# Landing buffers per step, gathers without staging, and a last half step in 19 vectors and then 8

## The chip, the cores and the metric

The kernel runs on one core of one Trainium2 chip. The metric is the device time of an execution in microseconds, from the first to the last activity; a profiled execution also has a span, which is the time from its first to its last recorded instruction. TensorE (PE) does the matrix products, VectorE (DVE) and ScalarE (ACT) the copies and element-wise work, GpSimd (POOL) and SyncE (SP) issue transfers here, and so does ACT.

## The reference

It is the forward pass of a recommendation model over 2048 samples, all in float32. There are 26 embedding tables of 12500 rows of 64 values; each sample takes one row of each table, and a bottom network turns 13 dense features into a 27th vector of 64.

```
x = relu(dense @ Wb0 + bb0)            # 13 -> 512
x = relu(x @ Wb1 + bb1)                # 512 -> 256
d = relu(x @ Wb2 + bb2)                # 256 -> 64
sp = emb[arange(26)[None, :], sparse_idx]        # 2048 x 26 x 64
T = concatenate([sp, d[:, None, :]], axis=1)     # 27 vectors a sample
Z = einsum('bnd,bmd->bnm', T, T)
inter = Z[:, li, lj]                   # 351 pairs below the diagonal
h = relu(concatenate([d, inter]) @ Wt0 + bt0)    # 415 -> 512
h = relu(h @ Wt1 + bt1)                # 512 -> 256
p = sigmoid(h @ Wt2 + bt2)             # 256 -> 1
```

## The kernel before

The 2048 samples are done in 8 steps of 256. A step has two halves, called h or u, of 128 samples each. The five engines run their own instruction lists and meet at semaphores.

**Rows come in on three queues.** POOL gathers 25 of the 26 tables (`gather`, line 307): one indirect transfer brings 128 rows of one table for one half into `rows[:, t, h]`, so a step has 50 gathers, in seven runs of up to four tables (`RUNS`). The indices for a step stand in `idx_step`; DVE copies them there from `idx_row` in two parts (`stage_head`, `stage_rest`, line 652), after the rows of the step before have landed, and `begin` makes POOL wait for that copy and for PE having turned the rows that are to be overwritten. The first 7 steps are a loop over 50 gathers; the last step is written out, first all of half 0, then all of half 1. The 26th table is fetched one row at a time: SP (line 277) issues 128 transfers of 256 bytes a step for half 0, ACT (line 634) the same for half 1, from addresses that each reads into registers 32 at a time. They land in `fetched`, which has two sides used in turn, and so SP and ACT wait for DVE (`move_fetched`, line 696), which copies a side into `rows`.

**A step on the engines.** PE turns each run of rows (`turn`, line 365: up to four transposes into one of two PSUM banks), and DVE spreads the turned values into `vecs_st` and `vecs_mv` (`spread`, line 702: one copy and two half copies). PE multiplies the vectors of each sample with each other (`gram`, line 397), DVE transposes the products back (`turn_gram`) and packs the 351 pairs (`pack`), PE turns them into features (`turn_feat`, line 429), and the top network follows: `top_0` (lines 440 and 446), `top_1` (lines 467 and 477), `logit`. The top network of a step is run between the turns of the next one (`land`).

**The last step** treats its halves one after the other, with copies shared by DVE and ACT: `turn_last` (line 381), `spread_last` (lines 569 and 707), `gram_last(h)` (line 419: 128 products on one half of the partitions), then `turn_gram`, `pack`, `turn_feat`, `move_feat` and the top network for that half. Each engine's order is written out in its `last_step`. For half 1, all seven runs must be in before `gram_last(1)` starts; then follow the transposes, three feature turns, 16 products of `top_0` of two records each with its dense part, `top_1_sum`, `logit`, the sigmoid and the store of the result.

Before the steps, weights are loaded on SP's and ACT's queues, and the bottom network runs in chunks of 512 samples, the last two of them between the first step's turns. DVE waits for all weights of the top network (`top_loaded`) before its first step.

Of the kernel before, what the change touches and what calls it, by code (L numbers as in the profile page):

```python
# [30 lines left out]
ALU = mybir.AluOpType  # L31
# [5 lines left out]
P = 128  # L37
# [46 lines left out]

def top_row_order():
# [13 lines left out]
def build(nc, x, idx, fetch_idx, emb, wb0, bb0, wb1, bb1, wb2, bb2, wt0, wt1, bt1, wt2, bt2, out):  # L99
# [3 lines left out]
    with ExitStack() as ctx:  # L103
# [6 lines left out]
        def sem(name):  # L110
# [6 lines left out]
        wt0_sb = sb("wt0_sb", [P, PAIR_TILES + 1, T0])  # L117
        wt1_sb = sb("wt1_sb", [P, T0 // P, T1])
# [10 lines left out]
        idx_raw = sb("idx_raw", [P, STEPS * STEP_COLS], I32)  # L129
        idx_neg = sb("idx_neg", [P, STEPS * STEP_COLS], I32)  # L130
        idx_base = sb("idx_base", [P, STEPS * STEP_COLS], I32)
        idx_row = sb("idx_row", [P, STEPS * STEP_COLS], I32)
        idx_step = sb("idx_step", [P, STEP_COLS], I32)
# [4 lines left out]
        fetched = sb("fetched", [P, 2, 2 * DIM])  # L138
# [11 lines left out]
        feat_t = sb("feat_t", [PAIR_ROWS, 2, PAIR_TILES, P])  # L150
        ht0_t = sb("ht0_t", [P, T0 // P, P])
# [20 lines left out]
        head_staged = sem("head_staged")  # L172
        rest_staged = sem("rest_staged")
        gathers_begun = sem("gathers_begun")
        rows_landed = [sem(f"rows_landed{r}") for r in range(NR)]
        rows_landed_last = [[sem(f"rows_landed_last{h}_{r}") for r in range(NR)] for h in range(2)]
        rows_turned = sem("rows_turned")
        fetch_idx_loaded = sem("fetch_idx_loaded")
        fetch_done = sem("fetch_done")
        fetch_landed = [[[sem(f"fetch_landed{h}_{side}_{q}") for q in range(PARTS // 2)] for side in range(2)]  # L180
                        for h in range(2)]
# [37 lines left out]

        def turned_rows(r):  # L220
# [12 lines left out]
        def turned_half(h, r):  # L233

            first, n = RUNS[r]
            part = slice(DIM * h, DIM * (h + 1))
            return (vecs_st[part, :, first:first + n].rearrange("p c t -> p t c"),
                    ps_turn[(h * NR + r) % 2][part, 0:n, :])

        def load_places(engine, h, q, i):  # L240

            _, places = nc.values_load_multi_w_load_instructions(
                fetch_at[h * PARTS + q:h * PARTS + q + 1, bass.ds(i * PART, PART)], engines=(engine,),
# [4 lines left out]
        def landing(side, h, p):  # L248
            return fetched[p:p + 1, side, h * DIM:(h + 1) * DIM].bitcast(U8)

        def unrolled_pairs(u):

            return (feat[:, u, :].rearrange("p (e i) -> p e i", e=DELTAS),
                    bass.AP(gram_s[u], SLOTS, [[WRAP * SLOTS, P], [SLOTS, DELTAS], [SLOTS + 1, VECS]]))

# [655 lines left out]
```

## Time and profile before

| what | value |
|---|---|
| median of 3 runs | 532.41 us (531.70 to 534.49) |
| the profiled execution | 532.94 us |
| its span | 530.9 us |
| mean granted clock of TensorE | 0.72 of full speed |
| busy: POOL, PE, DVE, ACT | 379.9, 307.7, 245.5, 13.8 us |
| transferred | 16.88 MB in 19968 packets |

The busy times are sums over stages with different limits, so the table says which engine has the most to do and not what sets the end. For that, one reads the chain of waits from the end backwards, and then the timeline of the engines that the chain passes through. Matrix products in float32 stand in the trace as two records each, transposes as one. "PEclk" is the granted clock of TensorE as a share of full speed: 1.00 is 2.4 GHz and 0.50 is 1.2 GHz. "DMA to landing" of a gather counts from its start on POOL to the semaphore that its rows raise.

### The profile page before, as it was taken

The numbers are of one execution on the slowest core, as the hardware profiler recorded it, in microseconds if no ns is written. First come the engines' busy times: TensorE is split into PE (matmuls) and PEld (weight loads), VectorE is DVE, ScalarE is ACT, GpSimd is POOL, SyncE is SP. The second block draws the span as 40 slices with busy tenths as digits, with TensorE's granted clock in tenths as the row PEclk, the third lists the DMA queues.
The fourth block names the chain that finished last, engine by engine and source line by source line (L and its number), as shares of the span: only waits on it lengthen the run. The fifth ranks groups of instructions, "written<-read, shape, count | busy, mean of one in ns | idle before, by whom it ended". The sixth has DMA issues, their size and how long they took to land.

```text
span 530.9 us, 12271 instructions
## 1 busy us (share of the span) xinstructions
PE 307.7 (58%) x3370; PEld 228.0 (43%) x3370; DVE 245.5 (46%) x375; ACT 13.8 (3%) x23; POOL 379.9 (72%) x406
## 2 busy tenths in 40 slices
PE   3799983774372732637436274366245744489776
PEld 1233432762262621626225252365124632377665
DVE  5435766644463344545246352376254732532220
ACT  1000000000000000000000000000000000021201
POOL 5777777777777777777777777777777777777710
PEclk9998895776667655777557775669567776579587
DMA  6445424444344433443344442444334443333310
GB/s 200 39 28 30 28 30 27 30 30 29 29 30 29 28 28 28 30 29 27 29 28 28 28 30 27 29 28 28 28 28 29 28 28 27 27 28 26 29 11 1
DMA packets 19968, 16.88 MB, mean 32 GB/s; under 512 B 11683, under 2 KB 12972, under 8 KB 19897
## 3 DMA queue, kind: packets, MB, share of 16 engines
q0 software_dynamic: 12800, 13.13, 31.8%
q1 hardware_dynamic: 4378, 2.68, 4.6%
q10 hardware_dynamic: 2732, 0.51, 3.4%
q14 instruction: 47, 0.39, 0.3%
q8 instruction: 11, 0.18, 0.1%
HBM read 16.28 MB, written 0.01 MB: 31 GB/s over the span
## 4 chain that ended last, share of the span: by engine, by line
POOL 50%; issue 20%; DMA 15%; PE 9%; DVE 6%; POOLq 0%; ACT 0%; DVEq 0%; ACTq 0%
POOL rows L307 50%; DMA rows<-in_emb,idx_step 14%; PE ps_t L343 3%; DVE vecs_mv L702 3%; PE ps_turn L351 1%; PE ps_turn L365 1%; PE ps_gram L334 1%; PE ps_feat L334 1%; PE ps_t L477 1%; DMA idx_raw<-in_idx 1%; PE ps_t L446 1%; PE ps_gram L419 1%; DVE hb L659 1%; DVE vecs_st L702 0%; PE ps_feat L446 0%
## 5 line engine op out<-in xcount | busy, mean ns | idle before, releaser
L307 POOL DMA_INDIRECT rows<-in_emb,idx_step x400 | 378.3, 946 | 126.3 <-issue 123.5
L365 PE MATMUL ps_turn<-ident,rows 128*128 128x128 f32 x182 | 41.3, 370 | 146.9 <-DMA rows<-in_emb,idx_step 138.2
L702 DVE COPY vecs_st<-ps_turn 128x512 f32<-128x512 f32 (+1 forms) x49 | 46.9, 958 | 117.2 <-PE ps_turn L365 116.8
L365 PEld LDWEIGHTS ps_turn<-ident,rows 128*128 128x128 f32 x182 | 27.8, 186 | 161.0 <-issue 145.0
L702 DVE COPY vecs_mv<-ps_turn 64x512 f32<-64x512 f32 (+1 forms) x98 | 96.2, 981 | 0.7
L397 PE MATMUL ps_gram<-vecs_mv,vecs_st 128*32 128x54 f32 x1792 | 40.6, 275 | 34.6 <-DVE vecs_mv L702 20.3
L397 PEld LDWEIGHTS ps_gram<-vecs_mv,vecs_st 128*32 128x32 f32 x1792 | 37.3, 156 | 39.6 <-DVE vecs_mv L702 23.1
L477 PE MATMUL ps_t<-wt_sb,ht_t 128*128 128x256 f32 x128 | 50.4, 562 | 0.0
L712 DVE STREAM_TRANSPOSE gram_s<-ps_gram 128x864 f32<-128x864 f32 x16 | 17.3, 1082 | 51.7 <-PE ps_gram L397 41.0
L477 PEld LDWEIGHTS ps_t<-wt_sb,ht_t 128*128 128x128 f32 x128 | 34.6, 284 | 14.5 <-issue 7.8
L446 PE MATMUL ps_t<-feat_t,wt_sb 117*128 117x128 f32 x192 | 38.2, 354 | 0.6 <-ACT feat_t L587 0.6
L446 PEld LDWEIGHTS ps_t<-feat_t,wt_sb 117*128 117x128 f32 x192 | 35.5, 270 | 0.9 <-ACT feat_t L587 0.9
L343 PE MATMUL ps_t<-hb,wb_sb 128*128 128x512 f32 x64 | 31.8, 654 | 3.1 <-DVE hb L659 3.1
L446 PE MATMUL ps_feat<-feat_t,wt_sb 117*128 117x128 f32 x192 | 28.1, 285 | 0.0
L446 PEld LDWEIGHTS ps_feat<-feat_t,wt_sb 117*128 117x128 f32 x192 | 26.0, 205 | 0.0
L429 PE MATMUL ps_feat<-ident,feat 128*117 128x128 f32 x48 | 13.3, 403 | 19.3 <-DVE feat L720 17.2
L343 PEld LDWEIGHTS ps_t<-hb,wb_sb 128*128 128x128 f32 x64 | 13.3, 214 | 21.0 <-issue 16.2
L569 ACT ACTIVATE vecs_st<-ps_turn 64x512 f32<-64x512 f32 (+1 forms) x7 | 6.9, 979 | 478.0 <-PE ps_turn L381 478.0
L429 PEld LDWEIGHTS ps_feat<-ident,feat 128*117 128x117 f32 x48 | 9.1, 256 | 22.8 <-DVE feat L720 18.8
L738 DVE SCALAR_TENSOR_TENSOR ht_w<-ps_t,wt_sb 128x256 f32<-128x256 f32 x16 | 6.8, 424 | 25.0 <-PE ps_t L477 24.9
L440 PE MATMUL ps_t<-d_t,wt_sb 65*128 65x128 f32 x64 | 17.3, 365 | 0.0
L467 PE MATMUL ps_t<-bt_sb,ones 1*128 1x256 f32 x32 | 16.9, 621 | 0.0
(57 smaller groups left out, 218.9 us busy)
## 6 DMA issues: line engine op xcount, KB each, us to landing
fetched<-in_emb SPq DMA_DIRECT2D x1024, 0.2 KB
fetched<-in_emb ACTq DMA_DIRECT2D x1024, 0.2 KB
rows<-in_emb,idx_step POOLq DMA_INDIRECT x400, 3.6
wt_sb<-in_wt SPq DMA_DIRECT2D x1, 1024.0 KB
wb_sb<-in_wb SPq DMA_DIRECT2D x1, 512.0 KB
wt_sb<-in_wt SPq DMA_DIRECT2D x1, 512.0 KB
idx_raw<-in_idx SPq DMA_DIRECT2D x1, 175.0 KB, 3.2
wt_sb<-in_wt ACTq DMA_DIRECT2D x1, 128.0 KB
```

The source lines that it names most:

```text
L307: nc.gpsimd.indirect_dma_start(rows[:, t, h * DIM:(h + 1) * DIM], None, emb_rows, bass.IndirectOffsetOnAxis(idx_step[:, c:c + 1], 0)).then ...
L334: nc.tensor.matmul(ps_b0[m], wb0_sb[:, m * P:(m + 1) * P], x_t[:, bass.ds(c * CHUNK, CHUNK)], start=True, stop=True).then_inc(b0_summed, 1)
L343: summed = nc.tensor.matmul((ps_t0, ps_t1)[m][:, :], wb1_sb[:, k, m * P:(m + 1) * P], hb0[:, k, :], start=(k == 0), stop=(k == B0 // P - 1))
L365: turned = nc.tensor.transpose(ps_turn[r % 2][:, j, :], rows[:, first + j, :], ident[:, :])
L397: summed = nc.tensor.matmul(ps_gram[32 * v:32 * v + 32, b, g * 2 * VECS:(g + 1) * 2 * VECS], vecs_st[:, c, :], vecs_mv[:, c, :, :].rearran ...
L429: turned = nc.tensor.transpose(ps_feat[u][0:PAIR_ROWS, k, :], feat[:, u, k * PAIR_ROWS:(k + 1) * PAIR_ROWS], ident[:, :])
L440: nc.tensor.matmul(top_0_blocks(u, m // 2)[:, m % 2, :], wt0_sb[0:D_ROWS, PAIR_TILES, m * P:(m + 1) * P], d_t[:, u, :], start=True, stop=F ...
L446: summed = nc.tensor.matmul(top_0_blocks(u, m // 2)[:, m % 2, :], wt0_sb[0:PAIR_ROWS, k, m * P:(m + 1) * P], feat_t[:, u, k, :], start=Fal ...
L467: nc.tensor.matmul(ps_t1[:, 0:T1], ones[0:1, :], bt1_sb[:, :], start=True, stop=False)
L477: summed = nc.tensor.matmul(ps_t1[:, 0:T1], ht0_t[:, k, :], wt1_sb[:, k, :], start=False, stop=(k == T0 // P - 1))
L702: moved = nc.vector.tensor_copy(to, source)
L712: nc.vector.transpose(gram_s[u][:, 0:VECS * SLOTS], unit_products(VECS)).then_inc(gram_turned, 1)
```

## The change

- `fetched` gets a place for each of the 8 steps in place of two sides. SP and ACT no longer wait for `move_fetched`, and their loops over steps are written out.
- `idx_step` and its copies by DVE are gone: POOL's gathers read `idx_row`, and `begin` waits for the indices once (`idx_ready`) and still for the turned rows. POOL's loop and DVE's loop over steps are written out.
- The last half is reordered. POOL gathers run 6 and then runs 0 to 3 of it (17 gathers), and last the eight tables 16 to 23, in eight gathers of another shape: each brings four tables for 32 samples. 19 vectors (18 tables and the dense one) are multiplied first, with 9 x 19 = 171 of the 351 pairs packed as before; the other 180 pairs come from products of 8 late vectors with all 27, done in four quarters of 32 samples (`gram_late`, 32 products of 64 x 32 with 64 x 8 each), which are transposed once (`stand_late`), turned in two tiles (`turn_late_feat`) and go through two more weight tensors.
- `wt0_early` and `wt0_late`, each 2 x 128 x 512 float32 (512 KB), are loaded on SP's queue ahead of `wt1`; the biases and dense part of the last `top_0` move into the middle of `gram_last(1)`.

```
-        idx_step = sb("idx_step", [P, STEP_COLS], I32)
-        fetched = sb("fetched", [P, 2, 2 * DIM])
+        fetched = sb("fetched", [P, STEPS, 2 * DIM])
+        wt0_early_sb = sb("wt0_early_sb", [P, len(EARLY_TILES), T0])
+        wt0_late_sb = sb("wt0_late_sb", [P, LATE_TILES, T0])
+LATE = 4 * HEAD
+LATE_N = 8
+QUARTERS = 4
+EARLY = VECS - LATE_N
+LATE_RUNS = [(q, 0, LATE_TILES) for q in range(QUARTERS - 1)] + [(QUARTERS - 1, k, 1) for k in range(LATE_TILES)]
+LAST_RUNS = [(0, r) for r in range(NR)] + [(1, NR - 1)] + [(1, r) for r in range(HEAD)]
...
             sp.wait_ge(fetch_done, 4)
-            with sp.Fori(0, STEPS // 2) as k:
-                for side in range(2):
-                    sp.wait_ge(fetched_moved, k * 2 + (side + 1))
+            for i in range(STEPS):
                 for q in range(PARTS):
...
-                pool.wait_ge(staged, i + 1)
+                pool.wait_ge(idx_ready, 3 if i else 1 + (lo >= HEAD))
                 pool.wait_ge(rows_turned, i * NR + hi)
...
+            for l, (q, tile, n) in enumerate(LATE_RUNS):
+                for k in range(tile, tile + n):
+                    c = STEPS * STEP_COLS + k * QUARTERS + q
+                    nc.gpsimd.indirect_dma_start(late_rows(q, k)[:, DIM:], None, emb_rows, ...)
...
     # PE, last step, from gram_last(0) on
                 gram_last(0)
-                turn_last(1, 0)
-                turn_feat(i, 0)
-                for r in range(1, NR - 3):
-                    turn_last(1, r)
-
+                turn_last(7)
+                turn_last(8)
+                turn_feat(i, 0)
                 top_0(i, 0, blocks=range(0, 2))
-                turn_last(1, NR - 3)
+                turn_last(9)
                 top_0(i, 0, blocks=range(2, 4))
                 top_1_bias(i, 0)
-                turn_last(1, NR - 2)
+                turn_last(10)
                 top_1_sum(i, 0)
-                turn_last(1, NR - 1)
+                turn_last(11)
                 gram_last(1)
-
-                top_0_d(i, 1, 0)
-                top_1_bias(i, 1)
-                turn_feat(i, 1)
-                top_0(i, 1, begun=True)
+                turn_late(0)
+                turn_late(1)
+                gram_late(0)
+                gram_late(1)
+                turn_feat_last()
+                turn_late(2)
+                top_0_early(0)
+                top_0_early(1)
+                gram_late(2)
+                turn_late(3)
+                turn_late(4)
+                top_0_early(2)
+                gram_late(3)
+                top_0_early(3)
+                turn_late_feat()
+                for m in range(T0 // P):
+                    top_0_late(m)
                 top_1_sum(i, 1)
...
+            def gram_late(q):
+                if q == 0:
+                    pe.wait_ge(gram_turned, STEPS * 4)
+                done = LAST_NR + (q + 1 if q < QUARTERS - 1 else len(LATE_RUNS))
+                pe.wait_ge(vecs_act, (done + 1) // 2)
+                pe.wait_ge(vecs_dve, (STEPS - 1) * NR + done // 2)
...
+            def stand_late():
+                dve.wait_ge(late_summed, QUARTERS)
+                products = ps_gram[:, :, 0:HALF * LATE_N].rearrange("p b (c v) -> p v b c", v=LATE_N)
+                nc.vector.transpose(late_s[:, :, :].rearrange("p k c -> p (k c)"), products).then_inc(late_stood, 1)
...
      # DVE, last step, behind turn_gram(i, 0)
+                spread_last(7)
+                spread_last(9)
                 relu_high(i, 0)
                 logit(i, 0)
+                spread_last(11)
+                turn_early()
+                spread_late(1)
+                spread_late(3)
+                stand_late()
+                move_late()
...
     # ACT, last step, behind move_feat(i, 0)
+                spread_last(8)
                 relu_top(i, 0)
+                spread_last(10)
+                spread_late(0)
                 pack(i, 1)
                 move_feat(i, 1)
+                spread_late(2)
+                spread_late(4)
+                move_late()
```

## Rows read from the trace of the kernel before

**Rows 1.** The page, costliest groups: busy us, mean ns, idle before, releaser.
```profile
L307 POOL DMA_INDIRECT rows<-in_emb,idx_step x400 | 378.3, 946 | 126.3 <-issue 123.5
```

**Rows 2.** Timeline of POOL, first and last gather: start us, us, instruction.
```profile
5.96 1.14 POOL L307 DMA_INDIRECT rows<-in_emb,idx_step  x1 [3.62 <-issue]
...
505.93 0.94 POOL L307 DMA_INDIRECT rows<-in_emb,idx_step  x1 [0.30 <-issue]
```

**Rows 3.** Waits of POOL (all) and SP (300:400): total us, times, longest.
```profile
POOL rows L307 <- DVE idx_step L652: 2.7, 6, 1.2
...
SPq L242 <- DVE rows L696: 19.7, 2, 12.8
```

**Rows 4.** Chain of waits, its last transfer: start us, us, what.
```profile
504.69 3.37 DMA rows<-in_emb,idx_step
```

**Rows 5.** Timeline around the last step; in brackets idle before and releaser.
```profile
452.98 1.54 PE L365 MATMUL ps_turn<-ident,rows 128*128 128x128 f32 x6 [5.79 <-DMA rows<-in_emb,idx_step]
...
457.11 0.18 DVE L652 COPY idx_step<-idx_row 128x18 int32 x1
...
508.10 0.66 PE L381 MATMUL ps_turn<-ident,rows 128*128 128x128 f32 x4 [0.63 <-DMA rows<-in_emb,idx_step]
...
511.43 1.64 PE L419 MATMUL ps_gram<-vecs_st 64*32 64x27 f32 x172 [0.73 <-issue]
...
515.07 1.27 PE L419 MATMUL ps_gram<-vecs_st 64*32 64x27 f32 x84 [2.00 <-issue]
```

**Rows 6.** Windows: us, PE, PEld, DVE, ACT, POOL busy, PEclk, DMA share, GB/s.
```profile
470.00:488.00 18.00, 17.22 (x113) 15.16 (x112) 5.03 (x11) 5.30 (x10) 13.73 (x15) 0.91 0.30 27
498.00:502.00 4.00, 3.63 (x18) 3.26 (x17) 1.04 (x1) 2.15 (x3) 2.97 (x4) 0.50 0.28 30
518.00:522.00 4.00, 2.77 (x11) 2.25 (x11) 0.00 (x0) 1.30 (x2) 0.00 (x0) 0.50 0.00 0
```

**Rows 7.** Gathers (line 307) started in 120:140, 295:320, 440:460, 460:480.
```profile
DMA to landing us min/median/max: 3.3/3.9/10.8
...
DMA to landing us min/median/max: 3.4/3.7/20.7
...
DMA to landing us min/median/max: 3.2/3.4/11.9
...
DMA to landing us min/median/max: 2.4/3.3/3.5
```

**Rows 8.** Timeline of the fetches on SP's and ACT's queues from 60 on.
```profile
60.07 380.34 SPq L277 DMA_DIRECT2D fetched<-in_emb  x896
...
61.38 380.05 ACTq L634 DMA_DIRECT2D fetched<-in_emb  x896
```

**Rows 9.** DMA queues in 0:20: packets, MB, share of 16 engines.
```profile
q1 hardware_dynamic: 2234, 2.41, 41.7%
```

**Rows 10.** Timeline of single pieces in the last step.
```profile
497.57 0.49 ACT L587 ACTIVATE feat_t<-ps_feat 117x384 f32<-117x384 f32 x1 [1.08 <-PE ps_feat L429]
...
499.61 1.09 PE L381 MATMUL ps_turn<-ident,rows 128*128 128x128 f32 x4 [0.37 <-ACT vecs_st L569]
...
505.00 1.05 DVE L707 COPY vecs_st<-ps_turn 64x512 f32<-64x512 f32 x1 [4.68 <-PE ps_turn L381]
...
510.74 0.59 DVE L707 COPY vecs_st<-ps_turn 64x256 f32<-64x256 f32 x1 [3.44 <-PE ps_turn L381]
...
516.38 1.08 DVE L712 STREAM_TRANSPOSE gram_s<-ps_gram 128x864 f32<-128x864 f32 x1 [4.58 <-PE ps_gram L419]
```

**Rows 11.** Chain of waits, the last top layer: start us, us, line, records.
```profile
522.51 1.28 PE ps_t L446 x6
...
525.79 0.67 PE ps_feat L446 x6
526.46 1.74 PE ps_t L477 x8
```

**Rows 12.** The page, costliest groups: DVE's copies of turned rows.
```profile
L702 DVE COPY vecs_mv<-ps_turn 64x512 f32<-64x512 f32 (+1 forms) x98 | 96.2, 981 | 0.7
```

More of the change, by code:

```diff
@@ L96, in top_row_order, with pair_row, early_row_order, late_row_order @@
     return order
-def build(nc, x, idx, fetch_idx, emb, wb0, bb0, wb1, bb1, wb2, bb2, wt0, wt1, bt1, wt2, bt2, out):
+def pair_row(a, b):
+    hi, lo = max(a, b), min(a, b)
+    return DIM + hi * (hi - 1) // 2 + lo
+def early_row_order():
+    order = np.full((len(EARLY_TILES), P), DIM + DELTAS * VECS + 1, np.int64)
+    for k, (lo, hi) in enumerate(EARLY_TILES):
+        for n in range(lo, hi):
+            delta, i = divmod(n, EARLY)
+            order[k, n - lo] = pair_row(EARLY_VECS[i], EARLY_VECS[(i + delta + 1) % EARLY])
+    return order
+def late_row_order():
+    order = np.full((LATE_TILES, P), DIM + DELTAS * VECS + 1, np.int64)
+    for k in range(LATE_TILES):
+        for jj in range(4):
+            j = EARLY + 4 * k + jj
+            for i in range(j):
+                order[k, 32 * jj + i] = pair_row(EARLY_VECS[i], EARLY_VECS[j])
+    return order
+def build(nc, x, idx, fetch_idx, emb, wb0, bb0, wb1, bb1, wb2, bb2, wt0, wt0_early, wt0_late, wt1, bt1, wt2, bt2, out):
     emb_rows = emb.rearrange("t v d -> (t v) d")
@@ L179, in build @@
         fetch_done = sem("fetch_done")
-        fetch_landed = [[[sem(f"fetch_landed{h}_{side}_{q}") for q in range(PARTS // 2)] for side in range(2)]
-                        for h in range(2)]
+        fetch_landed = [[sem(f"fetch_landed{h}_{i}") for i in range(STEPS)] for h in range(2)]
         fetched_moved = sem("fetched_moved")
@@ L452, in top_0 @@
-            def top_0(i, u, blocks=range(T0 // P), begun=False):
-                for m in blocks:
-                    if m > 0 or not begun:
-                        top_0_d(i, u, m)
+            def top_0(i, u, blocks=range(T0 // P)):
+                for m in blocks:
+                    if m == 0 and u == 0:
+                        pe.wait_ge(d_copied, i + 1)
+                    if m == 0 and u == 1:
+                        pe.wait_ge(t0_low, i * 2 + 1)
+                    nc.tensor.matmul(top_0_blocks(u, m // 2)[:, m % 2, :], wt0_sb[0:D_ROWS, PAIR_TILES, m * P:(m + 1) * P],
+                                     d_t[:, u, :], start=True, stop=False)
@@ L462, in top_1_bias, with turn_feat_last @@
+            def turn_feat_last():
+                pe.wait_ge(feat_packed, STEPS * 2)
+                for k, (lo, hi) in enumerate(EARLY_TILES):
+                    turned = nc.tensor.transpose(ps_feat[1][0:hi - lo, k, :], feat[:, 1, lo:hi], ident[:, :])
+                turned.then_inc(feat_turned, 1)
             def top_1_bias(i, u):
@@ L856, in _ @@
             dve.wait_ge(d_ready, CHUNKS)
-            with dve.Fori(0, STEPS // 2 - 1) as k:
-                step(k * 2 + 1, 1, k + 1)
-                step(k * 2 + 2, 0, k + 2)
+            for i in range(1, STEPS - 1):
+                step(i)
             last_step()
```

358 lines of the change are left out of this document (226 added, 132 removed).

## The prediction

> **What bounds the kernel now.** I read the costliest groups of instructions first: POOL's 400 gathers are busy 378.3 us, 946 ns each, and nearly all idle time before them, 123.5 of 126.3 us, is issue [rows 1]: some 0.3 us between two. The first gather starts at 5.96 us and the last at 505.93 [rows 2], so 399 steps of 1.253 us fill 500 of the span's 530.9 us. The change leaves this alone: 7 whole steps of 50, 25 for the first half of the last step, then 1 + 16 + 8 make 400 again. POOL's only real waits, for the staged indices, are 2.7 us in all [rows 3].
>
> Then I read the end of the chain of waits. The gather that starts at 504.69 lands 3.37 us later [rows 4], and PE turns its rows at once, at 508.10 [rows 5]. This looks as if the gathers alone set the end. But PE had stood idle only 0.63 us at that point [rows 5], and it carries a chain of its own: it turns the last rows of step 6 at 452.98, after a wait on a transfer [rows 5], is busy 17.22 of the 18 us from 470 to 488 [rows 6], and works with short stalls up to 508. So **two chains arrive within 0.63 us of each other**. A change that shortens only the first one's tail gains 0.6 us and then meets the second.
>
> What starts the second chain is a backlog of transfers. The slowest landing is 10.8 us around 130, 20.7 around 310, 11.9 around 450 and 3.5 after 460, while the median stays at 3.3 to 3.9 [rows 7]. Most parts of a gather land early and one part late, and this ends when the fetches of table 25 end: SP and ACT issue 896 each in the 380 us up to 441 [rows 8], and 128 each before. I conclude that these one-row fetches load one DMA engine above its rate, and that a gather's share on that engine lands last. The row at 452.98 fits: the 348th gather, the last that it needs, started near 441 (5.96 + 347 x 1.253). The Trainium skill (DMA: Bandwidth & Descriptors, "Why a DMA increments its semaphore by 16 and not by 1") lets a one-partition transfer of SP or ACT run on the lowest-numbered engine alone; the rows agree, though none names the engine, and were the fetches spread, the backlog and with it the sum below would give way to the second rival.
>
> **The change, part by part.** The sum is made against the profiled execution: span 530.9, device time 532.94, which is 0.53 above the median of 532.41. The difference found is added to the median.
>
> *Fetches into a buffer per step.* SP's 19.7 us of waiting for the moved rows, in two waits between 300 and 400 [rows 3], go, and ACT's like ones; both queues issue to their end without a pause, some 20 us earlier than 441. The work on the loaded engine is the same number of fetches and gathers. None of the stretches of rows 7 before 453 is without backlog, so bringing issues forward lengthens it in the middle and does not end it sooner. Gain 0. POOL has room: the rows of a step's last run are reused 40 us of gathers after they were issued, against a backlog that I estimate at 25 to 33 us (20.7 at 310, continued to 414 without the pause).
>
> *Two more weight tensors*, 512 KB each, ahead of wt1 on SP's queue. In the first 20 us queue 1 moved 2.41 MB in 41.7% of 16 engines' time [rows 9], or 8.3 us per engine: 1.05 MB more is 3.6 us on each, also on the loaded one, where everything behind shifts. DVE's own wait for these weights comes before its first step, near 48 us, and is covered by the bottom network's work. I take +3.6, from 0 (the engine finds room) to +7 (below).
>
> *Staging removed.* The idx_step copy between the last two spreads, 0.18 us [rows 5], goes: -0.2 on the second chain. POOL's 2.7 us go too, but only bring the last gather forward, which is not late any more: 0. Eight memsets on DVE lie under the first index load: 0. Unrolling POOL's loop: nothing, since the last 50 gathers are straight code already and keep the same step (504.69 to 505.93 [rows 2, 4]).
>
> *The last half on PE, up to the end of its main product.* Nothing changes until the first half's features are moved at 498.06 (a copy that starts at 497.57 and takes 0.49 [rows 10]). From there PE runs, in the new order: top layer blocks 0 and 1, 3.4 us at the low clock (16 records of 0.213, from 1.28 for 6 [rows 11]); four turns, 1.09 [rows 10]; blocks 2 and 3, 1.8 at the high clock (0.67 for 6 [rows 11]) to 3.4 at the low; the bias 0.4, a quarter of the second layer; turns, 0.66 [rows 5] to 1.09; the second layer 1.74 [rows 11]; turns 0.66 to 1.09; then DVE's copy, 1.05 [rows 10]. Together 10.8 to 13.3 us: the product starts at 508.9 to 511.4 against 511.43 [rows 5]. Before, it took 2.9 us of work and 2.0 us of a stall with no releaser, ended at 516.35 [rows 5]; now it holds the bias and four dense matmuls (0.4 + 0.9), and as the stall lies behind a run of nothing but small matmuls, the work put in should shorten it, by an estimate to 0.7. It ends at 513.8 to 516.3. I take -0.8, nearer the low-clock end because the clock stood at 0.50 from 498 to 502 [rows 6] and PE has no more to do then than before; bounds -2.5 to 0.
>
> *The tail behind it.* Before: 530.9 - 516.35 = 14.55 us. Now, on the path: two transposes of 896 columns, 1.1 (864 take 1.08 [rows 10]); two small copies on DVE 0.7 (one of 256 columns is 0.59 [rows 10]); 32 matmuls 0.73 (128 take 2.9); two feature turns 0.66; two row turns 0.55; ACT's copies 0.8; 8 records of early pairs 1.7 (0.213 each, low clock [rows 11]); 32 matmuls 0.73; two turns 0.55; 4 records 0.85, which cover the last copy; 32 matmuls 0.73; 4 records 0.85, which cover the last transpose; two turns 0.66; a copy 0.35; 16 records of late pairs 3.4; second layer 1.74 [rows 11]; logit, sigmoid and store 2.7. This is 18 us plus small gaps if the clock is low, 16.4 if it is high from the late pairs on (0.67 for 6 [rows 11]), 14.2 if it is high throughout. Before, the clock stood at 0.50 from 518 to 522 [rows 6], after a thinly filled stretch like the one that the new order has. I take 16.9: +2.3, bounds -0.4 to +3.4. **In other words the new tail is made of more and smaller links**, and pays back what it saved only if the last landing were the bound; the eight late gathers land by 508 at the latest, 6 us before PE can use them.
>
> Sum: 3.6 - 0.2 - 0.8 + 2.3 = +4.9. The span becomes 535.8, the profiled execution 537.8, and from the median 532.41 + 4.9 = 537.3.
>
> **Rivals.**
> *The weights find room* on the loaded engine at the start; the rest as above: 532.41 - 0.2 - 0.8 + 2.3 = 533.7, no change that can be told (0.5% is 2.7 us). For it: no row shows that engine full in the first 20 us, when the weights come.
>
> *The backlog is gone before step 6 ends*, because the fetches are issued by some 420: faster. The last gather of step 6 starts at 443.3 and its rows would land at 446.7, 6.3 us before the turn at 452.98: 532.41 - 6.3 - 0.2 - 0.8 + 2.3 = 527.4. It decides from the point where the loaded engine serves fetches faster without gathers beside them than with them. Against it: the backlog is largest just before SP's wait and smaller after it [rows 3, 7], as for a fixed amount of work, and work brought forward still has to be done.
>
> *Gathers starve*: slower still. The longer the fetches run without a pause, the longer a gather's rows on that engine share it, and the last four runs of step 6 then land in one bunch near 455; DVE needs three copies of 0.98 us for each run [rows 12], so the first half of that bunch alone, two runs of 2.9 us, comes on top of part of the 3.6, and the chain starts up to 7 us late: 540.7. The Trainium skill (the same page, "Queues, rings and completion order") has each engine take turns between the queues packet by packet. By that rule the fetches' own queue would be the one to back up, and gathers would lag by their share alone; the 20.7 us of rows 7 show that they do lag, so the trace bears out a shared backlog at least, and which queue is served first can't be read here.
>
> *The last gather sets the end*, as in the chain of waits before: it starts near 503.5, lands at 506.9, and one turn, one copy, 32 matmuls, transpose, two turns, copy, late pairs, second layer and store are 11 us: span 518, or 519.5 from the median. PE's chain would have to be some 18 us shorter than I count.
>
> **How the numbers follow.** Forecast 0.50, around 537.3, its own range 534 to 541; gathers starve 0.13; weights find room 0.18; backlog gone 0.13; last gather 0.06. The forecast's low edge adds 0.02 to no change, and this is 0.5%, about what a measurement of this kernel can tell. So faster 0.19, same 0.20, slower 0.61. The range reaches to 527, which takes in the backlog-gone case, and up to 543 for the starved one with a low clock.
>
> **What would show it.** SP's and ACT's fetches end near 415 to 425 (right part); the slowest landing around 400 is 25 us or more, and step 6's last rows are turned at 455 to 459 (backlog carried over) or at 447 to 449 (gone). The last half's main product starts 0 to 2 us earlier relative to that. PE, not a DMA, is what the late turns wait behind: the late gathers land before the main product ends. The stretch from that end to the span's end is 16 to 18 us. POOL's last gather starts near 503.5 with an unchanged step. The prediction is wrong if PE waits on a landing in the last 15 us, or if the tail behind the main product is under 13 us.

## The result and the profile after

The changed kernel takes 538.46 us (median; single executions from 536.13 to 540.39) against 532.41 for the kernel before, run beside it: a ratio of 1.0101 with a 95% interval of 1.0064 to 1.0137. It is **1.0% slower**, as forecast (537.3), and the profiled execution has a span of 538.1 us in place of 530.9. The number was right; the runs below show that two of its four terms were not.

The page's costliest groups of the changed kernel (busy us, mean ns, idle before and its releaser): POOL is what it was in [rows 1].

```profile
L392 POOL DMA_INDIRECT rows<-in_emb,idx_row x392 | 370.4, 945 | 122.6 <-issue 119.3
```

Its timeline, the fetches on both queues (start us, us) and the last gather; the fetches go on without a pause and end at 418 and 425, where [rows 8] had 441.

```profile
8.35 416.74 ACTq L818 DMA_DIRECT2D fetched<-in_emb  x1024
9.79 408.48 SPq L363 DMA_DIRECT2D fetched<-in_emb  x1024
...
504.43 0.94 POOL L419 DMA_INDIRECT rows<-in_emb,idx_row  x1 [0.30 <-issue]
```

The landing of the gathers that start in 120:140, 340:400, 440:460 and 460:480. The median is that of [rows 7]. The slowest one grows to 21.3 us in 340:400, where the kernel before has 15.0, and is still 11.9 after 440.

```profile
DMA to landing us min/median/max: 3.3/3.8/14.6
...
DMA to landing us min/median/max: 3.3/3.7/21.3
...
DMA to landing us min/median/max: 3.2/3.4/11.9
...
DMA to landing us min/median/max: 2.3/3.2/3.5
```

The median needs care: the gathers of one run raise one semaphore, and the view counts its increments sixteen at a time, in order, so only the last gather of a run shows when all rows are there. The increments themselves say more. Of the 128 that the eight gathers of one run raise (step 5, tables 20 to 23), 120 are in by 380.7, and the other eight, as many as there are gathers, come from 389.8 to 398.3: one part in sixteen of each gather is late.

The fetches' own packets are about two to a fetch (956 for 497 issued in 200:300), so a fetch is not spread over the 16 engines. They come at nearly one pace, whatever is issued. In 300:340 SP and ACT issue 143 fetches in the kernel before, where SP waits, and 198 in the changed one; here are the packets of their queues, first before, then after. The last of them come by 450 before and by 447 after, though the last fetch is issued 16 us earlier.

```profile
q10 hardware_dynamic: 196, 0.03, 3.7%
q1 hardware_dynamic: 169, 0.02, 3.4%
...
q10 hardware_dynamic: 195, 0.03, 4.4%
q1 hardware_dynamic: 192, 0.02, 3.5%
```

The chain of waits (start us, us, what) where step 6 ends: a gather that started at 429.54 takes 20.46 us to land, and PE turns its rows at once. This is the backlog reaching the second chain, as at 452.98 in [rows 5], though here with the run before the one of that row.

```profile
429.54 20.46 DMA rows<-in_emb,idx_row
450.12 1.11 PE ps_turn L458 x4
```

PE's timeline from there to the end (start us, us, line, shapes, records; in brackets idle before and releaser). L503 is a step's product, L531 the last step's two halves, L550 the late quarters, L616 and L570 the early and late pairs, L641 the second layer.

```profile
457.17 0.69 PE L458 MATMUL ps_turn<-ident,rows 128*128 128x128 f32 x2 [0.23 <-DVE rows L872]
461.67 0.59 PE L503 MATMUL ps_gram<-vecs_mv,vecs_st 128*32 128x54 f32 x16 [3.82 <-DVE vecs_mv L878]
...
490.35 1.60 PE L531 MATMUL ps_gram<-vecs_st 64*32 64x27 f32 x119 [0.68 <-ACT vecs_st L743]
493.57 2.17 PE L531 MATMUL ps_gram<-vecs_st 64*32 64x27 f32 x128 [1.61 <-issue]
497.03 0.33 PE L531 MATMUL ps_gram<-vecs_st 64*32 64x27 f32 x9 [1.29 <-issue]
...
516.05 1.13 PE L531 MATMUL ps_gram<-vecs_st 64*32 64x19 f32 x85 [0.24 <-issue]
517.11 1.11 PE L487 MATMUL ps_turn<-ident,rows 128*128 128x128 f32 x4
518.53 0.71 PE L550 MATMUL ps_gram<-vecs_st 64*32 64x8 f32 x38 [0.31 <-DVE gram_s L914]
519.89 1.45 PE L550 MATMUL ps_gram<-vecs_st 64*32 64x8 f32 x90 [0.65 <-issue]
522.39 2.08 PE L616 MATMUL ps_t<-feat_t,wt_early_sb 86*128 86x128 f32 x8
...
526.84 1.04 PE L550 MATMUL ps_gram<-vecs_st 64*32 64x8 f32 x64
529.82 2.07 PE L570 MATMUL ps_t<-late_t,wt_late_sb 128*128 128x128 f32 x8 [0.37 <-ACT late_t L753]
533.39 1.96 PE L641 MATMUL ps_t<-wt_sb,ht_t 128*128 128x256 f32 x8
```

The late rows are turned at 517.11 with no wait, right behind the product, though the last gather started at 504.43: PE, not a transfer, is the bound. The product ends at 517.18 (516.05 + 1.13), and the stretch from there to the span's end is 20.9 us, where the kernel before had 14.55. Three marks account for all of the difference between the two profiled spans. Step 6's product starts 2.65 us later (461.67 against 459.02). From there to the end of the last half's product it takes 55.5 us instead of 57.3, 1.8 less, although the first half's product holds two stalls (1.61 and 1.29) where there was one of 1.53. And the tail is 6.4 longer: 2.65 - 1.8 + 6.4 = 7.2 = 538.1 - 530.9.

The windows of the tail (us, busy us and instructions of PE, PEld, DVE, ACT, POOL, then granted clock, DMA share, GB/s): PE is busy nearly throughout, at the low clock level (1.2 GHz) up to 530.

```profile
517.00:522.00 5.00, 4.04 (x148) 3.45 (x140) 1.79 (x4) 1.15 (x4) 0.00 (x0) 0.50 0.02 7
522.00:526.00 4.00, 3.96 (x77) 3.36 (x76) 0.12 (x1) 0.94 (x3) 0.00 (x0) 0.50 0.02 4
526.00:530.00 4.00, 3.63 (x76) 2.98 (x75) 1.00 (x3) 0.66 (x2) 0.00 (x0) 0.50 0.00 0
530.00:535.00 5.00, 5.00 (x24) 4.79 (x24) 0.43 (x1) 0.38 (x1) 0.00 (x0) 0.65 0.00 0
```

### The profile page after: what moved, and what is told of

Same layout as the page of the kernel before. It is cut to its first block, busy times and chain, and to the rows that moved or that the text cites. A ratio compares the mean times of both kernels' runs of the same rounds, so it can differ in the third digit from the quotient of the medians.

```text
span 538.1 us, 12484 instructions
## 1 busy us (share of the span) xinstructions
PE 316.1 (59%) x3635; PEld 233.2 (43%) x3635; DVE 243.8 (45%) x372; ACT 14.1 (3%) x27; POOL 379.6 (71%) x406
## 4 chain that ended last, share of the span: by engine, by line
POOL 59%; issue 21%; PE 12%; DMA 4%; DVE 2%; ACT 0%; POOLq 0%; ACTq 0%; DVEq 0%
POOL rows L392 59%; DMA rows<-in_emb,idx_row 4%; PE ps_t L641 2%; PE ps_gram L531 1%; PE ps_t L598 1%; PE ps_gram L503 1%; PE ps_turn L474 1%; PE ps_feat L598 1%; PE ps_gram L550 1%; PE ps_t L631 1%; DVE gram_s L904 1%; DMA idx_raw<-in_idx 1%; DVE vecs_mv L878 1%; PE ps_t L616 0%; PE ps_t L570 0%
## 5 line engine op out<-in xcount | busy, mean ns | idle before, releaser
L392 POOL DMA_INDIRECT rows<-in_emb,idx_row x392 | 370.4, 945 | 122.6 <-issue 119.3
L458 PE MATMUL ps_turn<-ident,rows 128*128 128x128 f32 x182 | 42.8, 378 | 150.4 <-DMA rows<-in_emb,idx_row 141.5
L458 PEld LDWEIGHTS ps_turn<-ident,rows 128*128 128x128 f32 x182 | 28.5, 190 | 165.1 <-issue 156.3
L503 PE MATMUL ps_gram<-vecs_mv,vecs_st 128*32 128x54 f32 x1792 | 40.2, 270 | 30.6 <-DVE vecs_mv L878 17.5
L641 PE MATMUL ps_t<-wt_sb,ht_t 128*128 128x256 f32 x128 | 52.5, 582 | 0.0
L503 PEld LDWEIGHTS ps_gram<-vecs_mv,vecs_st 128*32 128x32 f32 x1792 | 36.6, 152 | 35.8 <-DVE vecs_mv L878 20.3
L641 PEld LDWEIGHTS ps_t<-wt_sb,ht_t 128*128 128x128 f32 x128 | 36.2, 297 | 15.5 <-issue 8.5
L904 DVE STREAM_TRANSPOSE gram_s<-ps_gram 128x864 f32<-128x864 f32 x15 | 16.2, 1082 | 47.2 <-PE ps_gram L503 39.7
L598 PE MATMUL ps_t<-feat_t,wt_sb 117*128 117x128 f32 x180 | 34.2, 342 | 0.2 <-ACT feat_t L772 0.2
L598 PEld LDWEIGHTS ps_t<-feat_t,wt_sb 117*128 117x128 f32 x180 | 32.3, 262 | 0.4 <-ACT feat_t L772 0.4
L598 PE MATMUL ps_feat<-feat_t,wt_sb 117*128 117x128 f32 x180 | 25.1, 276 | 0.0
L580 PE MATMUL ps_feat<-ident,feat 128*117 128x128 f32 x45 | 11.9, 389 | 19.0 <-DVE feat L920 17.9
L598 PEld LDWEIGHTS ps_feat<-feat_t,wt_sb 117*128 117x128 f32 x180 | 22.8, 193 | 0.0
L580 PEld LDWEIGHTS ps_feat<-ident,feat 128*117 128x117 f32 x45 | 8.0, 239 | 21.7 <-DVE feat L920 19.5
```

What stands on the lines that cost most here:

```text
L392: nc.gpsimd.indirect_dma_start(rows[:, t, h * DIM:(h + 1) * DIM], None, emb_rows, bass.IndirectOffsetOnAxis(idx_row[:, c:c + 1], 0)).then_ ...
L458: turned = nc.tensor.transpose(ps_turn[r % 2][:, j, :], rows[:, first + j, :], ident[:, :])
L503: summed = nc.tensor.matmul(ps_gram[32 * v:32 * v + 32, b, g * 2 * VECS:(g + 1) * 2 * VECS], vecs_st[:, c, :], vecs_mv[:, c, :, :].rearran ...
L580: turned = nc.tensor.transpose(ps_feat[u][0:PAIR_ROWS, k, :], feat[:, u, k * PAIR_ROWS:(k + 1) * PAIR_ROWS], ident[:, :])
L598: summed = nc.tensor.matmul(top_0_blocks(u, m // 2)[:, m % 2, :], wt0_sb[0:PAIR_ROWS, k, m * P:(m + 1) * P], feat_t[:, u, k, :], start=Fal ...
L641: summed = nc.tensor.matmul(ps_t1[:, 0:T1], ht0_t[:, k, :], wt1_sb[:, k, :], start=False, stop=(k == T0 // P - 1))
```

## The experiments

My theory: PE's chain sets the end; it starts when step 6's rows have landed, late because of the backlog that the one-row fetches pile up, made worse by the new weights; and the new tail has more and smaller links. The rivals: the weights cost nothing; the backlog does not matter or had gone; the last gather sets the end. All ratios are to the kernel before, run beside each kernel.

**The front alone.** The kernel before with the fetch buffers and direct indices of the change, and the old last half.

```diff
-        fetched = sb("fetched", [P, 2, 2 * DIM])
+        fetched = sb("fetched", [P, STEPS, 2 * DIM])
...
-                    bass.IndirectOffsetOnAxis(idx_step[:, c:c + 1], 0)).then_inc(landed, 16)
+                    bass.IndirectOffsetOnAxis(idx_row[:, c:c + 1], 0)).then_inc(landed, 16)
```

> The kernel before with a buffer per step for the fetches and with gathers that read the index table directly, and nothing else of the change: the old last half, no new weights. Theory (a fixed amount of one-row work on one engine, so bringing it forward changes nothing at step 6's end): the last rows of step 6 are turned at 452 to 454, the span is 530 to 531.5, ratio 0.997 to 1.001; the largest landing between 340 and 400 rises to 21 or more. Rival (the fetches end earlier, so the backlog is gone when step 6 ends): turned at 447 to 449, and then only the last gather bounds, which now starts 2.5 us earlier, so a span near 528, ratio 0.993 to 0.996.

Measured: 533.25 us beside 533.39, ratio 0.9996 (0.9976 to 1.0016). Step 6's last run is turned at 454.83, a little later than expected, and its product starts at 459.19 (before: 459.02); the slowest landing in 340:400 is 20.8, just short of 21. Buffers and staging are worth nothing, as the theory said, but not because nothing moves. PE's turns of step 6's fifth run (tables 16 to 19), first in the kernel before, then here, and of its sixth run (tables 20 to 23) here:

```profile
441.27 1.11 PE L365 MATMUL ps_turn<-ident,rows 128*128 128x128 f32 x4 [8.75 <-DMA rows<-in_emb,idx_step]
...
447.58 1.11 PE L358 MATMUL ps_turn<-ident,rows 128*128 128x128 f32 x4 [7.60 <-DMA rows<-in_emb,idx_row]
...
453.34 1.06 PE L358 MATMUL ps_turn<-ident,rows 128*128 128x128 f32 x4
```

By the semaphores' increments the fifth run is complete at 447.5 in place of 441.2, and the sixth at 448.9 in place of 452.9; in the changed kernel it is 450.0 and 451.4. So the last rows do come earlier, but in one bunch with those before them: when they come, PE still has the second layer to do before it can turn them, which the kernel before had done by 447, to stand idle for 5.79 us up to 452.98 [rows 5]. Between the two profiles the effects cancel.

**The front and the weights.** The same, and the two tensors are loaded though nothing reads them.

```diff
+            sp.dma_start(wt0_early_sb[:, :, :], wt0_early.rearrange("k p n -> p k n")).then_inc(top_loaded, 16)
+            sp.dma_start(wt0_late_sb[:, :, :], wt0_late.rearrange("k p n -> p k n")).then_inc(top_loaded, 16)
```

> The run with the front alone, and in addition the two 512 KB weight tensors loaded where the change loads them, though nothing reads them; the last half is the old one. Theory (they push everything on the loaded engine back): 2 to 3.6 us over the run with the front alone, step 6's last rows turned 2 to 3.6 us later. Rival (they find room at the start): no difference, within 0.5 us.

Measured: 533.00 us, ratio 1.0001 (0.9978 to 1.0024): no cost that can be told. Between two such intervals 2 us could hide, the forecast 3.6 could not. My theory falls here, and the slowdown is left to the last half.

**The weights late.** The other way round: the changed kernel without that load at the start.

```diff
-            sp.dma_start(wt0_early_sb[:, :, :], wt0_early.rearrange("k p n -> p k n")).then_inc(top_loaded, 16)
-            sp.dma_start(wt0_late_sb[:, :, :], wt0_late.rearrange("k p n -> p k n")).then_inc(top_loaded, 16)
...
+            sp.wait_ge(rows_turned, STEPS * NR + 3)
+            sp.dma_start(wt0_early_sb[:, :, :], wt0_early.rearrange("k p n -> p k n")).then_inc(last_loaded, 16)
+            sp.dma_start(wt0_late_sb[:, :, :], wt0_late.rearrange("k p n -> p k n")).then_inc(last_loaded, 16)
...
+                    pe.wait_ge(last_loaded, 32)
                     pe.wait_ge(feat_moved, STEPS * 2)
```

> The changed kernel, but the two new weight tensors are loaded on SP's queue when the third run of the last step has been turned (near 470), and PE waits for them before their first use. Theory: step 6's rows are turned 2 to 3.6 us earlier than in the changed kernel and the time falls by as much, from 538.5 to 535 to 536.5. Rival (they found room at the start): 538 to 539; if the late load disturbs the last gathers, more than that.

Measured: 538.65 us, ratio 1.0102 (1.0072 to 1.0133), the same as the changed kernel's, as the rival said. Its one profile has step 6's last run at 455.02, 2.15 us earlier than in the changed kernel's, and the medians show nothing of that: single executions of either differ by 4 us, so a shift of 2 us between two profiles is no evidence by itself. I had taken the 2.65 us above for the weights' price on first reading.

**The fetches with rests.** The changed kernel; SP and ACT begin a step's fetches only when POOL has come to the last part of the step before (SP's queue is shown, ACT's has the same).

```diff
             for i in range(STEPS):
+                if i:
+                    sp.wait_ge(gathers_begun, 3 * i)
                 for q in range(PARTS):
```

> The changed kernel, but SP and ACT begin the fetches of a step only when POOL begins the last three runs of the step before, about 22 us ahead of that step's own gathers. The same fetches, with a rest of some 11 us in each step. Theory (the backlog on the one engine delays step 6's rows, and PE's chain from there to the end sets the time): the largest landing falls from 20.9 to under 8 us from 200 on, step 6's last run is turned at 448 to 451 in place of 457.17, and the time falls by 5 to 8 us, to 530.5 to 533.5. Rival (PE and DVE have no slack before step 6's end, or the last gathers bound the end): the landings fall all the same, but the time stays within 1 us of 538.5.

Measured: 529.73 us, ratio **0.9922** (0.9893 to 0.9952): 8.7 us below the changed kernel (9.5 by the two ratios), a little more than expected, and faster than the kernel before. No kernel here that does the whole work has a lower median. SP's waits (us in all, times, longest; it waits for POOL's queue), which add up to the rests; only four of the seven steps behind the first begin with one:

```profile
SPq L324 <- POOLq L390: 41.9, 4, 11.7
```

The fetches are let go earlier than I had worked out, since POOL's queue runs ahead of its gathers: it raises this semaphore for the last time at 448.0, and the gathers behind that start at 463. The fetches end at 457. The slowest landing is still 14.5 in 200:260, where I had expected less than 8, and at most 6.3 from there on. The landings in 340:400 and 440:460:

```profile
DMA to landing us min/median/max: 3.4/3.6/6.2
...
DMA to landing us min/median/max: 3.3/3.5/6.0
```

The timeline: the end of step 6 (L460 and L505 are L458 and L503 of the changed kernel), the last part of the last half's product, and the store of the output:

```profile
448.81 0.68 PE L460 MATMUL ps_turn<-ident,rows 128*128 128x128 f32 x2 [1.99 <-DMA rows<-in_emb,idx_row]
451.54 3.17 PE L505 MATMUL ps_gram<-vecs_mv,vecs_st 128*32 128x54 f32 x128 [2.05 <-DVE vecs_mv L882]
...
507.62 1.91 PE L533 MATMUL ps_gram<-vecs_st 64*32 64x19 f32 x128
...
527.92 0.39 SPq L369 DMA_DIRECT2D out<-probs  x1
```

The slowest landing falls from 21.3 to 6.2 with the same fetches, step 6's product starts at 451.54 in place of 461.67, and the end follows. The backlog is what delays PE's chain in the changed kernel. The tail is not touched: the product ends at 509.53, the span at 529.8, 20.3 us.

**Half of the fetches.** The same question with the load itself halved, and no rests. This kernel leaves out half of table 25's rows, so it does not do the whole work.

```diff
-                for q in range(PARTS):
+                for q in range(PARTS // 2):
...
-                    dve.wait_ge(fetch_landed[h][i], 16 * P)
+                    dve.wait_ge(fetch_landed[h][i], 8 * P)
```

> The changed kernel with half of the one-row fetches left out: those for partitions 64 to 127 of table 25, whose buffer is zeroed instead, so the results for those rows are not the reference's. No rests. Theory (the one-row fetches are what loads the one engine): the largest landing stays under 8 us after 250, step 6's last run is turned at 448 to 451, the time is 529 to 533, as with the paced fetches. Rival (what helped the paced run was its rests' place, or fewer issues at the end, not the load): landings of 10 us or more around 300 or 440, and 535 or more.

Measured: 529.05 us, ratio 0.9923 (0.9898 to 0.9947); its fetches go on at the same pace and end by 211. Up to there the landings grow as in the changed kernel (16.1 at most in 160:210); in 340:400 they are these.

```profile
DMA to landing us min/median/max: 3.2/3.4/3.7
```

This is the median of the other kernels with no slow end. Step 6's last run is turned at 444.38, still earlier than expected. So it is the fetches that make a gather's slowest part late. The Trainium skill (DMA: Bandwidth & Descriptors, "Why a DMA increments its semaphore by 16 and not by 1") has a transfer of SP or ACT that can't be shared out, as that of a single value, use the lowest-numbered engine alone. The trace agrees that one engine carries the load: a fetch leaves about two packets, and one part in sixteen of each gather is late; which engine it is, no row tells.

**The old last half with rests.** The front alone, and in both fetch loops the rests of the paced run.

```diff
+                if i:
+                    sp.wait_ge(gathers_begun, 3 * i)
```

> The run with the front alone (old last half), with the same rest for the fetches in each step as in the paced run. Theory (with the old last half two chains arrive together, and without the backlog only the last gather is left as the bound): the rows of step 6 are complete 5 to 8 us earlier, but PE then waits at about 507 for the last gather, which starts at 504.5, so only 0.5 to 2 us are gained, 531 to 533, and the paced run with the new last half stays ahead of it by 1.5 to 3 us. Rival (the new last half is dearer by its 6 us of tail wherever it stands): 524 to 527, ahead of the paced run.

Measured: 532.73 us, ratio 0.9991 (0.9971 to 1.0012). PE now waits for gathers four times in the last half, 7.2 us in all; at 507.09 it is for the last gather but one, which started at 503.68:

```profile
492.12 1.11 PE L376 MATMUL ps_turn<-ident,rows 128*128 128x128 f32 x4 [0.53 <-DMA rows<-in_emb,idx_row]
...
496.98 1.12 PE L376 MATMUL ps_turn<-ident,rows 128*128 128x128 f32 x4 [3.74 <-DMA rows<-in_emb,idx_row]
...
502.11 0.66 PE L376 MATMUL ps_turn<-ident,rows 128*128 128x128 f32 x4 [0.98 <-DMA rows<-in_emb,idx_row]
...
507.09 0.84 PE L376 MATMUL ps_turn<-ident,rows 128*128 128x128 f32 x4 [1.91 <-DMA rows<-in_emb,idx_row]
```

So the kernel before stands between its two chains as [rows 4, 5] said: with the second one 9 us early (its product starts at 450.22), the last half's gathers alone hold the end where it was. The four medians together, with their ratios to the kernel before, tell what each part is worth:

| | fetches without rests | with rests |
|---|---|---|
| old last half | 533.25 (0.9996) | 532.73 (0.9991) |
| new last half | 538.46 (1.0101) | 529.73 (0.9922) |

The new last half costs 5.2 us (5.6 by the ratios) where PE's chain is the bound, and gains 3.0 (3.7) where the gathers are.

**The late gathers first.** POOL issues the eight late gathers ahead of the second half's other 17: in the changed kernel, the loop over LAST_RUNS moves behind the one over LATE_RUNS.

```diff
-            for h, r in LAST_RUNS[NR:]:
-                first = RUNS[r][0]
-                for t in range(first, first + GATHERED[r]):
-                    gather(STEPS - 1, t, h, rows_landed_last[h][r])
...
             for l, (q, tile, n) in enumerate(LATE_RUNS):
...
+            for h, r in LAST_RUNS[NR:]:
+                first = RUNS[r][0]
+                for t in range(first, first + GATHERED[r]):
+                    gather(STEPS - 1, t, h, rows_landed_last[h][r])
```

> The changed kernel, but POOL issues the eight late gathers ahead of the 17 of the second half, so that the late rows have landed by 497 and the rows that the main product needs last by 507 to 508. Theory (neither landing is the bound in the changed kernel, PE's own chain is): 537.5 to 539.5, as the changed kernel; PE turns the main product's last run near 510 as before. Rival (the last landings do set the end): faster by 2 us or more if the tail waits for the late rows, slower by 2 us or more if the main product's rows now bind.

Measured: 539.28 us, ratio 1.0115 (1.0091 to 1.0139), as the changed kernel. PE's timeline has no wait for a landing from 485 on: no landing of the last half is the bound there.

**The tail in another order**, on the paced kernel; ACT's third late copy moves ahead of its copy of the features.

```diff
-                gram_late(0)
-                gram_late(1)
+                turn_late(2)
+                turn_late(3)
                 turn_feat_last()
...
+                turn_late(4)
+                for q in range(QUARTERS):
+                    gram_late(q)
+                for m in range(T0 // P):
+                    top_0_early(m)
                 turn_late_feat()
```

> The paced run with the tail in another order: all five late turns and the feature turn first, then the four quarters of the late product in one go, then the four blocks of the early pairs in one go, then the rest as it was. The same instructions on PE, 7 switches fewer. Theory (the tail is long because the small matmuls scattered through it keep the granted clock at 0.50 nearly to the end): the clock rises some 4 us into the unbroken stretch of full-size matmuls, the stretch from the main product's end to the end of the span falls from 20.3 to 17 to 18.5, and the time from 529.7 to 526.5 to 528.5. Rival (it is long by its amount of work and its waits): 20 to 21.5, the time 529.5 to 531, since the last copies are no longer covered by the early pairs.

Measured: 530.96 us, ratio 0.9965 (0.9943 to 0.9986), 1.2 above the paced kernel, with intervals that overlap. The tail is 22.1 us (508.18 to 530.3). Its windows from the early pairs on show full-size matmuls nearly without a gap, at the low level all the same:

```profile
516.00:520.00 4.00, 4.00 (x61) 3.98 (x55) 0.45 (x1) 0.00 (x0) 0.00 (x0) 0.50 0.01 4
520.00:524.00 4.00, 3.63 (x17) 3.23 (x17) 0.29 (x1) 0.66 (x2) 0.00 (x0) 0.50 0.02 4
```

In this profile the theory fails: the order in one go did not raise the clock, and the tail is 1.8 us longer, past even the 21.5 that the rival allowed. That this is for the copies which the old order hides under the early pairs was not tried. Nor is it settled for every execution: three of the twelve have a mean granted clock of 0.73 or more and spans of 527.9 to 528.5, against 530.3 here, and in which stretch they gained it was not recorded.

**Extra matmuls**, on the paced kernel, at three places: ahead of the last half's product, between its two parts, and behind the first two late turns.

```diff
+            def fill(n):
+                for _ in range(n):
+                    nc.tensor.matmul(ps_feat[1][:, :, :].rearrange("p a c -> p (a c)"), wt0_sb[:, 0, 0:P],
+                                     wt0_sb[:, 0, :], start=True, stop=True)
...
                 turn_last(11)
+                fill(1)
                 gram_last(1)
                 turn_late(0)
                 turn_late(1)
+                fill(1)
```

With one at each place:

> The paced run with three extra matmuls of 128x128 by 512 columns whose result nothing reads: one ahead of the last half's main product (where PE waits about 1.2 us anyway), one between its two halves, one behind the first two late turns (where it waits 0.3 us). Each takes 0.85 us at the high clock level and 1.7 at the low one by the trace's rate for full-size matmuls (0.107 or 0.213 for a record of 128 columns, four records' worth of columns in two passes). Theory (the tail is 4 us longer than counted mostly because the granted clock falls to 0.50 in the small matmuls and stays there): the clock holds above 0.50 for part of the tail, the stretch from the main product's end to the span's end falls from 20.3 to 16 to 18.5, and the time is 527 to 529.5. Rival (the clock does not answer to work put in here, or the tail is long by its waits and its number of links): the stretch is 20 to 22.5, the time 530.5 to 533.

Measured: 529.84 us, ratio 0.9938 (0.9915 to 0.9962): the paced kernel's time. With 3, 3 and 2:

> As the run with three extra matmuls, with 3, 3 and 2 of them. Theory (the clock): it holds for longer than with three, the stretch behind the main product is 14 to 17.5 less what the fill itself takes there (1.7), and the time 528 to 531, since about 4 us of fill are not covered. Rival (the clock does not answer): each extra matmul costs 1.7 us where PE did not wait, the time 537 to 542.

Measured: 532.22 us, ratio 0.9985 (0.9961 to 1.0009). Its windows from the product's end at 509.97 on, with the clock in the last column but two:

```profile
510.00:514.00 4.00, 4.00 (x140) 2.61 (x140) 1.79 (x4) 1.20 (x4) 0.00 (x0) 1.00 0.01 4
514.00:518.00 4.00, 3.51 (x143) 3.00 (x142) 0.39 (x1) 1.30 (x4) 0.00 (x0) 1.00 0.01 4
518.00:522.00 4.00, 2.23 (x18) 1.61 (x10) 0.74 (x2) 0.28 (x1) 0.00 (x0) 0.61 0.02 4
```

And the stall in its timeline, in which the clock falls:

```profile
519.81 1.01 PE L624 MATMUL ps_feat<-feat_t,wt_early_sb 86*128 86x128 f32 x3 [1.41 <-issue]
```

The clock does answer: it holds at 1.00 to some 512 with three and 518 with eight extra matmuls, where the paced kernel has 0.50 from 504.6 on. From the first late quarter to the turn of the late features it takes 8.4 us with eight (512.21 to 520.61, of which 1.41 are that stall) against 9.8 in the paced kernel (510.88 to 520.66). So the low level is worth up to 2.8 us of that stretch. But the tails are 19.9 (507.07 to 527.0, 1.0 of it fill) and 20.1 (1.9 of it fill). I had expected 16 to 18.5 with three and no more than 17.5 with eight, and in neither case does the time fall; nor does it rise as the rivals had it. The clock is a part of the tail's length, and what it gave was spent on the fill and on a stall. How large a part stays open: in both runs it had fallen again before the late pairs.

## Why the prediction was right, and where it was not

The forecast 537.3 and its own range of 534 to 541 held the time, and the sign was right, but the sum of +4.9 was made of the wrong parts: +3.4 for weights and front and +1.5 for the last half, where the runs give 0 and some 5.3 us (ratios of 1.0101 and 1.0001). That the number came out is luck.

- **Fetch buffers and staging**, 0 and -0.2: the price was right (the front alone), and so was a fixed amount of work at one pace. That nothing ends sooner was not: step 6's last rows came 4.0 us earlier in that profile (448.9 for 452.9), and the bunch took it back. The expected backlog was too long: 25 us or more around 400, where it stops near 21. Why it grows no further while the fetches go on is open.
- **Weights**, +3.6 from 0 to +7: the step that failed is the one from 3.6 us of work on each engine to 3.6 us of delay on the loaded one, "where everything behind shifts". No row showed that engine full in the first 20 us, as the rival said. The work did come, queue 1's share in 0:20 rising from 41.7 to 54.9% (the line below), or 2.6 us on each engine, and the runs show no delay from it: the rival's cost, 0, was the true one, and that the weights found room fits it, though no row shows the room. Its time, 533.7, was not, because of the tail.

```profile
q1 hardware_dynamic: 2769, 3.46, 54.9%
```

- **The last half up to its product's end**, -0.8 from -2.5 to 0: counted as the prediction does, from the move of the first half's features (here it ends at 501.44), it takes 15.74 us in place of 18.29, or 2.55 less, at the lower bound. Ahead of that 0.7 us are lost, which makes the 1.8 above, with 1.4 us of additional stall in the first half's product that I had not foreseen.
- **The tail**, +2.3 from -0.4 to +3.4: +6.4, outside; this is the other step that failed. Three slips. The list as it stands adds up to 18.8, not 18. It holds three quarters of the late product, where there are four: 19.5. And I took 16.9, trusting the clock to rise with the late pairs, though the row that I cited for the kernel before [rows 6] had it low; it stayed at 0.50 to 530. The remaining 1.4 us up to 20.9, each group of matmuls counted to the start of the next: the four quarters take 4.0 us and a stall of 0.65, in place of 4 x 0.73 = 2.9, and the 32 records of the early and late pairs 7.6 in place of 6.8. That is 2.5 us, so other links must have given back 1.1; which ones is not followed here.
- **The two chains** were read rightly, and this is the part that carried the prediction: the late gathers have landed before PE comes to them, the late turns wait behind PE (517.11), and moving their order changes nothing. The rival of the last gather (519.5) needed a chain on PE 18 us shorter than counted, and it came out longer.
- **The backlog gone** did not come true by earlier fetches: PE still waits for a backlogged transfer in step 6 (450.12), and the fetches' packets come no faster. Taking the backlog away by rests is worth 8.7 us here, where 6.3 was the estimate. **Gathers starve** did not come true as priced: no landing is over 21.3, and the front alone costs nothing. Its bunch did, though of two runs and near 450: the fifth and the sixth are complete at 450.0 and 451.4.

Two errors of 3.6 and 4.1 us with opposite signs cancelled: the weights cost nothing where 3.6 was forecast, and the tail 6.4 where 2.3 was.

## What to carry to other kernels

Where two chains end within a microsecond of each other, first ask which one a rearrangement lengthens: the same new last half costs 5.2 us or gains 3.0, depending on which chain is the bound. A share of mean DMA time is not a delay: before it enters a sum, a row must show that someone waits for that engine then. Issuing transfers earlier may bring them hardly earlier: here the last fetch was issued 16 us sooner, and the last packets came 3 us sooner. Queues that run far ahead of their use could be given rests here at no cost, and with the new last half that brought forward what everything else waited for.

## What the runs showed of the hardware

**A backlog that saturates.** One-row transfers issued without a pause from two queues, about 5 a us (497 in 200:300), are carried out at some 4.8 (956 packets, two to a fetch). One part in sixteen of each gather falls behind with them, and the slowest landing rises to 20 to 21 us and stays there for some 150 us, up to the gather of 429.54. Rests of 42 us in all bring it to 6.2.

**Stalls with no releaser.** In the unrolled last step PE stands for 0.7 to 2.4 us once or twice in the first half's product, 256 records of small matmuls, in every kernel here, in some kernels in later small matmuls too, and once in the top layer (the 1.41 above). In the stretch around 491 to 494 of the changed kernel, which holds the stall of 1.61, the DMA queues (packets, MB, share) are

```profile
q0 software_dynamic: 77, 0.08, 38.6%
q8 instruction: 1, 0.02, 2.0%
```

and one such packet stands in 517:520 of the run with eight extra matmuls too. The Trainium skill (Runtime: NRT & Kernel Launch, "Instruction fetch mechanics") has instructions arrive in blocks of 16 KiB and calls the cost of crossing into the next one mostly hidden; in these rows it is not, if the packet is the cause. That it is was not tried. It can't be the packet alone: two of them stand in 509:514 of the paced kernel, where PE has no such stall. Nor is it shown that a stall lowers the clock: with eight extra matmuls it fell from 1.00 to 0.50 inside the stall of 1.41 us that begins at 518.4, but with three it was at 0.50 in 512.3:512.55, while PE was busy, just before a stall of 0.77.
